# Strict alternation of relative and plain attention groups in a two-layer transformer kernel

### Which function is being tuned?

```python
x = L0_attn_x                                   # (8, 512, 128)
xn = _layernorm(x)
x = x + _L0_attn_ref(xn, ...) + _L0_ffn_ref(xn, ...)
...
def _L0_attn_ref(x, ...):                       # "plain", 16 heads of 8
    scores = einsum('bhqd,bhkd->bhqk', q, k) / sqrt(HEAD_DIM)
    out = einsum('bhqk,bhkd->bhqd', softmax(scores), v) @ w_out + b_out
    return x + out
def _L0_ffn_ref(src, ...):                      # "relative", 16 heads of 8
    ac = einsum('bihd,bjhd->bhij', q, k)
    bd = einsum('bihd,phd->bhip', q, p)[..., rel]
    src = src + einsum('bhij,bjhd->bihd', softmax((ac + bd) * scale), v) @ wo
    x2 = _layernorm(src, ln2_g, ln2_b)
    scores, idx = top_k(sigmoid(x2 @ sel_w), K)
    ...                                         # experts, weighted by gate
    return src + moe_out
```

### What does the change do?

The order of the eight groups becomes relative, plain, relative, plain and so on. The last relative group of a round is then the seventh and not the sixth, so that what hangs on `LAST_REL` moves 16 slots on. The value projection of the relative attention moves from 24 slots ahead of the round to 10 slots ahead of it. Every step is kept, each with its operation.

```diff
-KIND = (0, 0, 1, 0, 1, 0, 1, 1)
-HEADS_OF = (0, 1, 0, 2, 1, 3, 2, 3)
+KIND = (0, 1, 0, 1, 0, 1, 0, 1)
+HEADS_OF = (0, 0, 1, 1, 2, 2, 3, 3)
 GROUPS = 2 * NG
-LAST_REL, LAST_PLAIN = 5, 7
+LAST_REL, LAST_PLAIN = 6, 7
...
         put(b - 34, "proj", it, 1)
-        put(b - 24, "v", it, 0)
+        put(b - 10, "v", it, 0)
         put(b + 10, "v", it, 1)
```

### Where does the old version spend its time?

One profiled execution on the slowest core, in us unless ns is written; L12 is line 12 of the kernel. 1 busy time (PEld: TensorE's weight loads), 2 busy tenths in 40 slices (PEclk: granted clock), 3 DMA queues, 4 the chain that ended last, 5 costly groups with the idle time before them and its releaser, 6 DMA issues.

```text
span 2403.1 us, 29510 instructions
## 1 busy us (share of the span) xinstructions
PE 1964.7 (82%) x9822; PEld 1276.8 (53%) x9822; DVE 1404.0 (58%) x2846; ACT 1080.7 (45%) x1890; POOL 939.0 (39%) x982
## 2 busy tenths in 40 slices
PE   2899899899989989998998999899629825546575
PEld 1565566566556656655665665566329713323243
DVE  5656756665675666567566666755316445564543
ACT  0355545455555555555555555555403323434411
POOL 0432445235344433525443352444210067566214
PEclk9999999999999999999999999999859967767778
DMA  1000000000000000000000000000245511111023
GB/s 49 1 1 5 1 8 12 5 3 12 10 1 7 16 1 3 13 8 1 12 12 1 4 12 4 1 12 8 79 132 164 161 40 32 31 29 32 12 67 102
DMA packets 89998, 66.26 MB, mean 28 GB/s; under 512 B 11437, under 2 KB 82106, under 8 KB 89850
## 3 DMA queue, kind: packets, MB, share of 16 engines
q1 hardware_dynamic: 76762, 41.46, 5.9%
q0 software_dynamic: 10496, 21.58, 3.0%
q10 hardware_dynamic: 2592, 1.33, 0.2%
HBM read 35.80 MB, written 28.53 MB: 27 GB/s over the span
## 4 chain that ended last, share of the span: by engine, by line
PE 62%; DVE 17%; issue 7%; POOL 4%; DMA 4%; SPq 3%; ACT 2%; POOLq 1%; DVEq 0%; ACTq 0%
PE ring L900 10%; PE acc L940 9%; PE ring L923 8%; PE ring L929 4%; PE ring L927 4%; PE ring L928 4%; PE ring L903 3%; DVE negmax L1356 3%; PE misc L842 2%; DMA ys<-y_tm 2%; POOL yk L621 1%; DVE rot_a L1347 1%; PE acc L1103 1%; DVE rot_b L1348 1%; SPq L479 1%
## 5 line engine op out<-in xcount | busy, mean ns | idle before, releaser
L1356 DVE TENSOR_REDUCE negmax<-ring 128x1 f32<-128x512 f32 x1024 | 693.5, 687 | 395.8 <-PE ring L900 248.8
L695 ACT ACTIVATE probs<-ring 128x512 f32<-128x512 f32 x1024 | 604.0, 597 | 518.3 <-PE ring L929 379.2
L900 PE MATMUL ring<-kmask,qrep 96*128 96x512 f32 x1024 | 460.7, 450 | 43.6 <-DVE negmax L1356 42.0
L923 PE MATMUL ring<-qrep,kmask 128*128 128x512 f32 x1024 | 417.5, 409 | 10.9 <-ACT probs L695 9.5
L900 PEld LDWEIGHTS ring<-kmask,qrep 96*128 96x128 f32 x1024 | 194.0, 189 | 328.4 <-DVE negmax L1356 195.0
L940 PE MATMUL acc<-probs,vext 128*16 128x512 f32 x2048 | 272.3, 604 | 1.2 <-ACT probs L695 1.2
L584 POOL TENSOR_TENSOR rot_a<-rot_a,rot_b 128x512 f32<-128x512 f32 x128 | 163.7, 1279 | 196.1 <-DVE rot_b L1348 195.3
L543 POOL TENSOR_TENSOR pool_spare<-neghalf 128x1 f32<-128x1 f32 x64 | 12.5, 195 | 570.2 <-ACT krep L688 570.1
L923 PEld LDWEIGHTS ring<-qrep,kmask 128*128 128x128 f32 x1024 | 195.9, 192 | 72.0 <-ACT qrep L704 15.6
L621 POOL DMA_INDIRECT yk<-ys,slots x128 | 138.6, 1083 | 204.4 <-DMA ys<-y_tm 167.6
L589 POOL TENSOR_TENSOR u_lo<-rot_a,u_hi 128x512 fp32r<-128x512 f32 x128 | 164.6, 1286 | 98.5 <-ACT u_hi L700 98.5
(11 more groups left out here) (293 smaller groups left out, 2893.9 us busy)
## 6 DMA issues: line engine op xcount, KB each, us to landing
zin<-xs SPq DMA_DIRECT2D x160, 64.0 KB, 1.9
ys<-y_tm SPq DMA_DIRECT2D x40, 256.0 KB, 2.3
zin<-xs SPq DMA_DIRECT2D x40, 66.0 KB, 1.9
xs<-zeros SPq DMA_DIRECT2D x33, 64.0 KB, 1.5
x_in<-in_x SPq DMA_DIRECT2D x8, 256.0 KB, 2.8
xs<-xk,slots POOLq DMA_INDIRECT x128, 2.3
yk<-ys,slots POOLq DMA_INDIRECT x128, 2.5
yk<-ys SPq DMA_DIRECT2D x8, 256.0 KB, 4.8
```

The costliest lines, as they stand in the source:

```text
L695: act.activation(probs[:, i % 8, :], ring2[:, i % 2, :], ACT.Exp, scale=float(HD) ** -0.5).then_inc(ring2_free, 1)
L900: ins = pe.matmul(ring1[:, r % 2, :], qrep[0:96, g % 3, t * P:(t + 1) * P], kmask[0:96, HG * (g % 3) + h, :], start=True, stop=not rel(g))
L923: ins = pe.matmul(ring2[:, r % 2, :], kmask[:, HG * (g % 3) + h, at_keys], qrep[:, g % 3, :], start=True, stop=not rel(g))
L1356: dve.tensor_reduce(negmax[:, g % 2, t, h:h + 1], ring1[:, r % 2, :], AX.X, ALU.max, negate=True).then_inc(ring1_free, 1)
```

### How long did it take before?

| | |
|---|---|
| time, median of 3 runs | 2405.63 us (2402.08 to 2409.66) |
| profiled execution, its own time | 2404.88 us |
| span of the profiled execution | 2403.1 us |
| TensorE busy | 1964.7 us (82%) |
| VectorE busy | 1404.0 us (58%) |
| ScalarE busy | 1080.7 us (45%) |
| GpSimd busy | 939.0 us (39%) |
| TensorE's share of the chain that ended last | 62% |

### What happened to the run time?

Slower: a run takes 1.0% more time than it did.

The kernel with strict alternation took 2431.14 us in the median (2426.3 to 2438.09), against 2405.63 us before: a ratio of 1.0104, 95% interval 1.0079 to 1.0129. It is slower, by 25.5 us.

A forecast was written before the change was run, and what follows sets the result against it. TensorE was taken to bound the attention in steady rounds; idle time falling from 10.4 to about 5.5 us saves 39 us over eight rounds, less 11 at the end, so 28 us less: 2377 us, range 2355 to 2404.

The forecast's parts named there:

- The clean stretches: Steady rounds: one relative-then-plain and one plain-then-relative stretch cost about 46 us together, four such pairs 183 us.
- TensorE's idle time of 10.4 us a round: Steady rounds of 206.01 us: idle time falls to about 5.5 us, saving 4.9 us eight times, 39 us.
- layer norm and top-4 move 16 slots on: Once-a-round work moves largely into the next round's relative first group, where VectorE has slack; no separate size given.
- The saving: All eight rounds: 4.9 us less TensorE idle time in each, 39 us in all.
- waits the forecast named without a size: Projections now sit in a plain-then-relative stretch, whose shorter slots hide less, so some waits stay.
- The 195.6 us stay: TensorE's busy time in a whole round stays at 195.6 us, because every operation is left in place.
- The plain-then-plain stretch: Old order's stretch with little TensorE work, yet 24.69 us long with 22.00 busy; it goes with the change.
- The exposed end: Last round: the chain from the output projection, one group later, is exposed, about 11 us more before the scatters.
- The way to slower that the prediction named: Layer-norm, projection and transpose chains stall TensorE in short plain slots, saving nothing; tail 11 us or more; about 2418 us; slower 0.14.

### Why was the prediction wrong?

The forecast was 2377 us (2355 to 2404): 39 us saved over eight rounds, less 11 us at the end of the last one. The kernel took 2431.14. A stretch is the time from the transpose of one group's row maxima to that of the next; it holds one group's probability steps beside the next group's row maxima, and "plain-then-relative" names these two groups. The main cause of the loss is where the alternation puts the chain that hangs on the last relative group (output projection, second layer norm, selection of experts, scatter), which moved 16 slots on with it. It costs twice. In the last round the chain is exposed: moved by 16 slots alone, in the old order, it took the kernel from 2406.25 to 2421.81 us, 15.6 us. In the other rounds the end of the selection falls into a plain-then-relative stretch: with the selection of rounds 0 to 6 put 24 slots later, into a relative-then-plain stretch, the alternating kernel took 2397.59 us and not 2431.14, about 34 us less. The traces put these 34 us into that stretch: seven plain-then-relative ones with the selection took 49.6 us more than seven clean ones, and seven relative-then-plain ones with it 15.3 us more, a difference of 34.3. Against these two costs the rest of the change gave some 24 us (15.6 + 34 - 25.5, worked out from these, not measured by itself); with the selection moved, the last transpose of row maxima comes 24.9 us earlier than before the change, which agrees.

Point by point:

- The clean stretches, at about 46 us for a relative-then-plain and a plain-then-relative one: right. They take 25.83 and 19.96 us after the change, as before.
- TensorE's idle time of 10.4 us a round becoming about 5.5, for 39 us in all: wrong. It became 11.9 us. The step that failed is "layer norm and top-4 move 16 slots on, largely into the next round's relative first group, where VectorE has slack". Only the front of the selection landed there. Its end (the masks, the counts, the rank, the slot numbers) ran on into the plain stretch behind it, where a slot is three large matmuls and not five, and VectorE has a maximum of 0.69 us to deliver in each. Seven such stretches took 24.2 to 29.6 us each for 19.9. In the relative-then-plain stretch the same work added 2.2 us. VectorE's work as a whole was not too much for the plain stretch: 19.11 us of it would have fitted into 19.9. What did not fit was the block of 2.86 us of counts ahead of the maxima that TensorE waits for.
- The saving was too large even without that fault. With the selection moved a round still had 9.7 us of TensorE idle (205.17 - 195.47), and not 5.5. The largest part is the projections', whose waits the forecast named without a size: the stretch they moved to took 27.78 us with 23.00 busy.
- "The 195.6 us stay", TensorE's work as a fixed term: it stayed in the round shown (196.13), but in the round of the 29.60 us stretch TensorE was recorded busy for 200.76 us of 212.63, because matmuls took longer at a lower granted clock, 0.83 in that stretch and 0.94 in another.
- The plain-then-plain stretch as a loss that goes with the old order: wrong in its cause. With the projections left out of rounds 1 to 7 it fell from about 25 to 19.3 us with TensorE busy for 19.2; it was long because of the projections, and they took their waits along.
- The exposed end at 11 us: the mechanism was right and the size, an estimate without a working, too small; it measured 15.6. From the output projection to the rank it took 22.2 us before and 22.6 after, so nothing was shorter for running alone, and the output projection began 12.4 us behind the last transpose of row maxima where it had been 3.3 ahead of it, 15.7 us later. Uncovered, the chain leaves TensorE idle half of the time: in the 20 us from 1728 of the kernel after it was busy for 10.0, the granted clock was 0.59, and the transpose that took 0.66 us before took 1.06.
- The way to slower that the prediction named, stalls in the short plain slots that undo the saving and a tail of 11 us or more, at 2418 us, was the one that happened, with more loss than it allowed. It named the layer norm, the projections and the transposes; the selection, whose move took 34 us back, it did not name.

What the even mix of kinds gives by itself can be read in part from the kernel before. It has two stretches of the kinds that went which carry little else: the relative-then-relative one of the first round, without a selection, and the plain-then-plain one of the last, which prepares no next round.

```profile
87.09:114.80 27.71, 27.16 (x132) 19.16 (x130) 14.61 (x23) 11.59 (x20) 10.79 (x12) 1.00 0.01 2
...
1684.70:1702.17 17.47, 16.50 (x90) 8.84 (x88) 11.85 (x20) 10.48 (x19) 0.00 (x0) 1.00 0.67 238
```

Together that is 45.2 us, for the 45.8 of the pair that replaces them. The first has no group before it whose end runs into it; the alternating kernel's first stretch is 1.4 us shorter than a later clean one of its kind (24.42 for 25.83), so the comparison is good to about that much. By these stretches the even mix has about 1 us a round to give at most, and what moved the time was which stretch the once-a-round work fell into. No run took all of that work away to show it directly.

The parts do not add by round. With alternation in rounds 0 to 6 alone the kernel took 2412.05 us, in round 7 alone 2414.03: 5.8 and 6.5 us over the kernel before, not 25.5 together. A round's selection runs in the next round's stretches: round 7's first plain-then-relative stretch took 29.43 us behind an alternating round and 19.93 behind an old one, so that cost needs both. And alternation over seven rounds without the exposed end is still a loss; in its rounds 1 to 6 the stretch with the selection takes 24.2 to 29.6 us as well.

Still open: how the 34 us split between TensorE's waits for maxima and its lower clock. Up to the last transpose of row maxima, moving the selection took 15.2 us of recorded idle time away and 18.1 us of recorded busy time, but no run held the clock and kept the waits. Of the seven stretches one kept a clock of 1.00 and took 24.19 us; those at 0.94 took 26.4 to 26.5, those at 0.83 29.4 to 29.6. Nor was the value projection, which the change also moved, tried by itself: what it costs or gives is not shown, only that it stands where the change put it in the kernel with the selection moved, whose plain-then-relative stretch is clean.

### What carries over to other kernels?

Before changing an order of work, find in the trace a stretch of each kind that carries nothing but that work (the first and last rounds come near it, but lack what runs over from a neighbour); if the clean lengths add up to the same, the order mainly decides where the once-a-round work falls, and that is what must be placed. Follow each such step to the slot of its last operation, not of its first: a chain that starts in a stretch with slack can end in one without. Charge a serial chain that hid under other work at the length it had there when it is uncovered; this one took 22.2 us beside other work and 22.6 without it.

### What did the runs show of the hardware?

In the plain-then-relative stretch that holds the end of the selection, TensorE fell to its lower clock although the trace shows little idle time there, 2.57 us in 26.48. The window around the slow rotation matmuls in the kernel after:

```profile
744.00:748.50 4.50, 4.50 (x22) 3.92 (x22) 2.08 (x4) 1.23 (x3) 0.31 (x1) 0.65 0.01 4
```

It stands behind the wait of 2.19 us. TensorE is recorded busy for all of it, first with the rank's matmuls, which write 32 columns, and the granted clock is 0.65 on average. Matmuls of 512 columns took 0.63 us here and started 0.43 us apart; in the same stretch before the wait they took 0.40 us and started 0.23 us apart, and by 750 they took 0.40 us again. In the worst of these stretches the matmul right behind a wait of 2.20 us was slow already (0.79 us), and such matmuls take 0.63 us from 530.9 to 538.2, over 7 us. The two durations belong to the two levels, 1.2 and 2.4 GHz. The Trainium skill, "TensorE: Matmul & The Clock Gate", section "What's actually happening", says that a gate passes either half or all of the clock's pulses. The two spacings agree with that, and a mean like 0.65 is then a mixture of the two.

The length of a wait does not settle by itself whether the clock falls. In the kernel with the selection moved, one wait stands at the same place of every round, in the relative-then-plain stretch behind the projections. Two rounds, the wait and the stretch:

```profile
645.42 0.50 PE L901 MATMUL ring<-kmask,qrep 96*128 96x512 f32 x1 [1.82 <-DVE negmax L1357]
849.06 0.50 PE L901 MATMUL ring<-kmask,qrep 96*128 96x512 f32 x1 [1.82 <-DVE negmax L1357]
639.40:668.35 28.95, 27.13 (x129) 17.43 (x128) 15.02 (x24) 13.70 (x24) 9.03 (x11) 1.00 0.02 5
843.04:873.52 30.48, 28.66 (x130) 17.80 (x129) 15.02 (x24) 13.71 (x24) 9.03 (x11) 0.94 0.02 5
```

The wait is 1.82 us in both, and TensorE's work is the same but for one record, 129 and 130 matmuls; the clock was 1.00 in one and 0.94 in the other, which took 1.53 us longer. By as much these two rounds differ, 203.63 and 205.17 us.
